# Whole j tiles up to eight late ones in column halves, and every attention weight on VectorE

### What does this kernel compute?

```python
def reference(x, adj, W, a):            # x 4096x64 f32, adj 4096x4096 int32 (0 or 1), W 64x64, a 128x1
    Wh = x @ W
    e = (Wh @ a[:64, 0])[:, None] + (Wh @ a[64:, 0])[None, :]
    e = leaky_relu(e, negative_slope=0.2)
    scores = where(adj > 0, e, -9e15)
    h = softmax(scores, axis=1) @ Wh
    y = x + elu(h)
    return (y - mean(y, -1)) / sqrt(var(y, -1) + 1e-5)
```

### Which lines change?

Node block 1 is no longer cut in two halves. Its first 24 j tiles are taken whole, like block 0 (loads 32 to 55). Its last eight are taken twice in column halves: loads 56 to 63 bring columns 0 to 255 of each quarter, loads 64 to 71 columns 256 to 511. So the first half of the columns is done after load 63 and its epilogue (part 2) falls in the last eight half loads; the sums of the other half are copied by ScalarE to SBUF and added back by TensorE through an identity matrix. r of node block 1 is kept in SBUF (`r_late`), moved to PSUM for loads 38 to 63, and read from SBUF in the others. VectorE makes all weights, one instruction to a load; GpSimd's part of them is gone. The weights W and a are the first transfer of SyncE's queue instead of one of ScalarE's. In the prologue Wh is made for all of the first half of the j tiles, and TensorE has four stretches of matmuls on ones, whose results nobody reads, instead of two. The tail's buffers are those of part 0, so it waits for part 0's store.

```diff
...
 PROBS = 4
 OWN = 4
-WARM = (5, 2)
+WARM = (5, 3, 3, 4)
+LATE = 8
+B_FROM = 2 * 32 - LATE
+C_FROM = B_FROM + LATE
+TOTAL = C_FROM + LATE
 A_LOADS = 32
-HALF_LOADS = 16
-B_FROM = A_LOADS
-C_FROM = A_LOADS + HALF_LOADS
-TOTAL = A_LOADS + 2 * HALF_LOADS
-SUM_BANKS = ((3, 4, 5), (0, 1, 2), (5, 6, 7))
-R_BANK = (0, 6, 3)
+SUM_BANKS = ((4, 5, 6), (0, 1, 2), (3, 4, 5))
+R_BANK = (0, 4)
 LOW, HIGH, DEN = range(3)
 SMALL = 3
 Z_BANKS = (6, 7)
-OWN_BANKS = (4, 5)
-SPARE = (6, 7)
-PARTS = ((0, 0, 8), (0, 8, 8), (1, 0, 8), (2, 0, 4), (2, 4, 4))
+WH_BANKS = (4, 5)
+SPARE = 7
+IDLE = 6
+PARTS = ((0, 0, 8), (0, 8, 8), (1, 0, 8), (1, 8, 4), (1, 12, 4))
 TAIL = (3, 4)
-TURN_AT = (33, 35, 49)
-DIVIDE_AT = (34, 37, 50)
-EXTEND_AT = (34, 37, 50)
-ADD_H_AT = (36, 40, 52)
-EXP_AT = (39, 42, 54)
-ADD_EXP_AT = (38, 41, 53)
-AVERAGE_AT = (39, 43, 54)
-CENTRE_AT = (41, 44, 55)
-SQUARE_AT = (45, 48, 59)
-SUM_SQ_AT = (44, 46, 58)
-SCALE_AT = (46, 49, 60)
-WH_AT = (None, 0, 3, 4)
-TURN_WH_AT = (0, 1, 4, 5)
-WEIGH_AT = (2, 6)
+TURN_AT = (34, 35, C_FROM + 1)
+DIVIDE_AT = (36, 37, C_FROM + 2)
+ADD_H_AT = (38, 40, C_FROM + 3)
+EXP_AT = (40, 41, C_FROM + 6)
+ADD_EXP_AT = (39, 41, C_FROM + 4)
+AVERAGE_AT = (41, 43, C_FROM + 5)
+SQUARE_AT = (46, 48, TOTAL - 1)
+SUM_SQ_AT = (45, 47, TOTAL - 1)
+WH_AT = (1, 4)
+TURN_WH_AT = (3, 6)
 SUM_X_AT = 8
 SPREAD_X_AT = 9
 MEAN_AT = 12
-R_B_AT = 24
-R_C_AT = 44
+R_AT = (15, 18, 21, 24)
+R_MOVE_AT = 38
+EARLY_AT = C_FROM + 2
...
-        r_own = sb("r_own", [P, BANK])
+        r_late = sb("r_late", [P, BLOCK])
...
-        capped = sb("capped", [P, 2, BANK])
-        edges = sb("edges", [P, 2, BANK])
...
         def by_part(name, *cols):
-            return [sb(f"{name}{p}", [P, tiles, *cols]) for p, (_, _, tiles) in enumerate(PARTS)]
+            of = [sb(f"{name}{p}", [P, tiles, *cols]) for p, (_, _, tiles) in enumerate(PARTS[:TAIL[0]])]
+            return of + [of[0][:, 0:4], of[0][:, 4:8]]
...
-            if n < B_FROM:
-                return 16 * (n // RING + 1)
-            return 16 * (B_FROM // RING) + 32 * ((n - B_FROM) // RING + 1)
-        def block_of(n):
-            return 0 if n < B_FROM else 1 if n < C_FROM else 2
-        def tiles_of(n):
-            if n < B_FROM:
-                return ((n, 0),)
-            pair = (n - B_FROM) % HALF_LOADS
-            return ((2 * pair, 0), (2 * pair + 1, HALF))
-        def dve_cols(t, n):
-            return t[:, 0:BLOCK - BANK] if n < B_FROM else t
+            return 16 * (n // RING + 1)
+        def tile_of(n):
+            return n if n < A_LOADS else n - A_LOADS if n < C_FROM else n - A_LOADS - LATE
+        def node_block(n):
+            return 0 if n < A_LOADS else 1
+        def sums_at(n):
+            return 0 if n < A_LOADS else 1 if n < C_FROM else 2
+        def cols_of(n):
+            return slice(0, BANK) if n < B_FROM else slice(0, BANK // 2) if n < C_FROM else slice(BANK // 2, BANK)
+        def held(t, n):
+            wide = cols_of(n).stop - cols_of(n).start
+            return t[:, 0:QUARTERS * wide].rearrange("p (c n) -> p c n", c=QUARTERS)
+        early = e_rows[:, :, :].rearrange("p h n -> p (h n)")[:, 0:3 * BANK // 2].rearrange("p (k n) -> p k n", k=3)
...
         @block.sync
         def _(sp):
+            sp.dma_start(weights_s[:, :], weights_in).then_inc(w_landed, 16)
             for w in range(2):
                 cols = slice(w * HALF, (w + 1) * HALF)
                 sp.dma_start(xt_s[:, cols], xt[:, cols]).then_inc(xt_landed[w], 16)
...
             sp.dma_start(xn_s[:, :], xn).then_inc(xn_landed, 16)
             for n in range(RING, TOTAL):
                 sp.wait_ge(mask_ready, masked(n - RING))
-                if RING < n < RING + B_FROM:
-                    sp.wait_ge(edges_ready, n - RING)
+                rows = adj[node_block(n), tile_of(n)]
                 if n < B_FROM:
-                    sp.dma_start(ring[:, n % RING, :], adj[0, n]).then_inc(adj_landed[n % RING], 16)
-                    continue
-                first = HALF // QUARTERS * (block_of(n) - 1)
-                for jt, at in tiles_of(n):
-                    sp.dma_start(ring[:, n % RING, at:at + HALF].rearrange("p (c n) -> p c n", c=QUARTERS),
-                                 adj[1, jt].rearrange("p (c n) -> p c n", c=QUARTERS)
-                                 [:, :, first:first + HALF // QUARTERS]).then_inc(adj_landed[n % RING], 16)
+                    sp.dma_start(ring[:, n % RING, :], rows).then_inc(adj_landed[n % RING], 16)
+                else:
+                    sp.dma_start(held(ring[:, n % RING, :], n),
+                                 rows.rearrange("p (c n) -> p c n", c=QUARTERS)[:, :, cols_of(n)])\
+                        .then_inc(adj_landed[n % RING], 16)
...
-            last_quarter = slice(BLOCK - BANK, BLOCK)
-            def cap(n):
-                if n >= 3:
-                    pool.wait_ge(own_probs_ready, n - 2)
-                pool.wait_ge(r_own_ready, 1)
-                pool.tensor_scalar(capped[:, n % 2, :], r_own[:, :], 1.0, q[:, n:n + 1], ALU.min, ALU.max)\
-                    .then_inc(capped_ready, 1)
-            def find_edges(n):
-                if n >= 3:
-                    pool.wait_ge(own_probs_ready, n - 2)
-                pool.wait_ge(adj_landed[n % RING], landed(n))
-                pool.tensor_scalar(edges[:, n % 2, :], ring[:, n % RING, last_quarter], 1.0, 0.0,
-                                   ALU.min, ALU.max).then_inc(edges_ready, 1)
-            def own_weights(n):
-                pool.wait_ge(capped_ready, n)
-                pool.wait_ge(edges_ready, n)
-                if n >= PROBS:
-                    pool.wait_ge(probs_used, n - PROBS + 1)
-                pool.tensor_tensor(probs[:, n % PROBS, last_quarter], capped[:, n % 2, :], edges[:, n % 2, :], ALU.mult)\
-                    .then_inc(own_probs_ready, 1)
-            def weigh(tiles, turned):
-                pool.wait_ge(wh_turned, turned)
+            def weigh(tiles):
                 pool.tensor_tensor(v[:, tiles, 0:D], v[:, tiles, 0:D],
                                    v[:, tiles, D:D + 1].to_broadcast([P, tiles.stop - tiles.start, D]),
                                    ALU.mult).then_inc(v_ready, 1)
...
             pool.wait_ge(small_ready, 1)
             pool.wait_ge(w_ready, 1)
-            pool.wait_ge(q_ready, 1)
-            cap(1)
-            find_edges(1)
-            for n in range(1, TOTAL):
-                if n + 1 < B_FROM:
-                    cap(n + 1)
-                    find_edges(n + 1)
-                if n < B_FROM:
-                    own_weights(n)
-                if n == WEIGH_AT[0]:
-                    weigh(slice(OWN, JH), 2)
-                if n == WEIGH_AT[1]:
-                    weigh(slice(JH, JT), 4)
-                if n == EXTEND_AT[0]:
-                    pool.wait_ge(edgeless_ready, 1)
-                    pool.wait_ge(xn_landed, 16)
-                for p in range(TAIL[0]):
-                    if n == EXTEND_AT[p]:
-                        extend_x(p)
-                    if n == CENTRE_AT[p]:
-                        centre(p)
-                    if n == SCALE_AT[p]:
-                        scale(p)
+            pool.wait_ge(first_turned, 2)
+            weigh(slice(OWN, JH))
+            pool.wait_ge(wh_turned, 2)
+            weigh(slice(JH, JT))
+            pool.wait_ge(edgeless_ready, 1)
+            pool.wait_ge(xn_landed, 16)
+            extend_x(0)
+            extend_x(1)
+            centre(0)
+            centre(1)
+            scale(0)
+            scale(1)
+            extend_x(2)
+            centre(2)
+            pool.wait_ge(y_stored[0], 16)
             for p in TAIL:
                 extend_x(p)
+            scale(2)
         @block.scalar
         def _(act):
-            act.dma_start(weights_s[:, :], weights_in).then_inc(w_landed, 16)
             def make_first_mask(rest):
                 act.wait_ge(rest_landed if rest else adj_landed[0], 16)
                 cols = slice(rest * HALF, (rest + 1) * HALF)
...
                 act.wait_ge(adj_landed[n % RING], landed(n))
                 if n >= MASKS:
                     act.wait_ge(probs_ready, n - MASKS + 1)
...
                 act.activation(e_rows[:, half, :], ps[:, Z_BANKS[half], :], ACT.Exp,
                                bias=bias_q[:, :], scale=1 - SLOPE).then_inc(e_ready, 1)
-            def keep_r():
-                act.wait_ge(r_ready, 4)
-                act.activation(r_own[:, :], banks[:, 7 * BANK:8 * BANK], ACT.Copy).then_inc(r_own_ready, 1)
+            def keep_r(c):
+                act.wait_ge(r_ready, QUARTERS + c + 1)
+                act.activation(r_late[:, c * BANK:(c + 1) * BANK], ps[:, SPARE, :], ACT.Copy).then_inc(r_kept, 1)
+            def move_r():
+                for p in (0, 1):
+                    act.wait_ge(dve_steps[p], TURN_HIGH)
+                act.wait_ge(r_kept, QUARTERS)
+                for c in range(QUARTERS):
```

(224 more changed lines are left out.)

17 lines of the change are left out of this document (3 added, 14 removed).

### Where does the old version spend its time?

One profiled execution on the slowest core, in us unless ns is written; L12 is line 12 of the kernel. 1 busy time (PEld: TensorE's weight loads), 2 busy tenths in 40 slices (PEclk: granted clock), 3 DMA queues, 4 the chain that ended last, 5 costly groups with the idle time before them and its releaser, 6 DMA issues.

```text
span 209.2 us, 5717 instructions
## 1 busy us (share of the span) xinstructions
PE 190.0 (91%) x2414; PEld 84.6 (40%) x2414; DVE 166.5 (80%) x200; ACT 121.1 (58%) x88; POOL 104.5 (50%) x123
## 2 busy tenths in 40 slices
PE   4959999999999999999999999899999999999900
PEld 4423423233332333323235554454565545556500
DVE  2268574998079977755879999999999999999494
ACT  2246581977238765555663567675776756953042
POOL 3004999999999999999721401015414001050040
PEclk9995899999999999999999999999999999999995
DMA  5999999999999999999999999999999999980001
GB/s 182 396 426 423 418 423 423 418 417 420 418 420 421 418 421 415 416 347 350 349 349 348 349 349 348 347 348 348 349 348 349 347 347 350 346 302 29 3 0 50
DMA packets 39865, 70.75 MB, mean 338 GB/s; under 512 B 1696, under 2 KB 34848, under 8 KB 35744
## 3 DMA queue, kind: packets, MB, share of 16 engines
q1 hardware_dynamic: 39696, 70.26, 92.9%
q10 hardware_dynamic: 144, 0.13, 0.2%
HBM read 69.34 MB, written 1.05 MB: 337 GB/s over the span
## 4 chain that ended last, share of the span: by engine, by line
PE 53%; DVE 28%; issue 10%; POOL 4%; DMA 2%; ACT 1%; DVEq 0%; POOLq 0%; ACTq 0%
PE ps L680 47%; DVE probs L449 19%; DMA weights_s<-in_weights 2%; PE ps L664 2%; PE ps L649 2%; POOL probs L305 1%; DVE h_s L496 1%; DVE xe_s L508 1%; DVE row_sum L513 1%; POOL edges L297 1%; POOL capped L289 1%; DVE xe_s L502 1%; DVE sq_sum L524 1%; PE ps L657 1%; DVE den_s L477 1%
## 5 line engine op out<-in xcount | busy, mean ns | idle before, releaser
L680 PE MATMUL ps<-probs,v 128*32 128x256 f32 (+1 forms) x2304 | 172.2, 454 | 3.1 <-DVE probs L449 2.6
L449 DVE SCALAR_TENSOR_TENSOR probs<-ps,q,mask 128x1024 f32<-128x1024 f32 (+1 forms) x95 | 132.9, 1448 | 10.3 <-PE ps L680 10.2
L377 ACT ACTIVATE mask<-ring 128x2048 bf16<-128x2048 int32 (+1 forms) x63 | 106.8, 1700 | 56.6 <-DVE probs L449 52.4
L680 PEld LDWEIGHTS ps<-probs,v 128*32 128x32 f32 x2304 | 75.4, 110 | 97.2 <-issue 49.1
L305 POOL TENSOR_TENSOR probs<-capped,edges 128x512 f32<-128x512 f32 x31 | 39.8, 1285 | 0.0
L289 POOL TENSOR_SCALAR capped<-r_own,q 128x512 f32<-128x512 f32 x31 | 21.9, 707 | 19.0 <-ACT r_own L387 16.3
L325 POOL TENSOR_TENSOR h_s<-xe_s,mean 128x512 f32<-128x512 f32 x3 | 3.1, 1043 | 34.2 <-DVE mean L515 34.2
L297 POOL TENSOR_SCALAR edges<-ring 128x512 f32<-128x512 int32 x31 | 19.0, 613 | 0.0
L316 POOL TENSOR_TENSOR xe_s<-edgeless,iso 128x512 f32<-128x512 f32 (+1 forms) x5 | 4.4, 871 | 27.3 <-DVE den L480 27.3
L330 POOL TENSOR_TENSOR rstd<-var,minus_half 128x8 f32<-128x8 f32 x3 | 5.0, 1651 | 14.6 <-DVE var L528 14.6
L391 ACT ACTIVATE exp_s<-h_s 128x512 f32<-128x512 f32 (+1 forms) x5 | 2.7, 535 | 10.0 <-DVE h_s L496 10.0
(11 more groups left out here) (72 smaller groups left out, 63.4 us busy)
## 6 DMA issues: line engine op xcount, KB each, us to landing
ring<-in_adj SPq DMA_DIRECT2D x66, 512.0 KB, 8.7
ring<-in_adj SPq DMA_DIRECT2D x31, 1024.0 KB, 12.2
xt_s<-in_xt SPq DMA_DIRECT2D x2, 512.0 KB, 5.0
xn_s<-in_xn SPq DMA_DIRECT2D x1, 1024.0 KB, 24.0
out<-h_s SPq DMA_DIRECT2D x3, 256.0 KB, 8.4
out<-h_s SPq DMA_DIRECT2D x2, 128.0 KB, 1.9
weights_s<-in_weights ACTq DMA_DIRECT2D x1, 129.0 KB, 4.7
```

The source lines that it names most:

```text
L377: act.activation(dve_cols(mask[:, n % MASKS, :], n), dve_cols(ring[:, n % RING, :], n), ACT.Relu)\
L449: made = dve.scalar_tensor_tensor(out=probs[:, n % PROBS, at:at + wide], in0=banks[:, R_BANK[blk] * BANK:R_BANK[blk] * BANK + wide], scala ...
L680: mm = pe.matmul(ps[quarter(c), SUM_BANKS[blk][part], 0:wide], v[:, jt, part * SQUARE:(part + 1) * SQUARE], probs[:, n % PROBS, at + c * w ...
```

### How fast was the old version?

| what | before |
|---|---|
| time, median of 3 runs | 211.0 us (210.92 to 211.66) |
| time of the profiled execution | 210.97 us |
| span of its profile | 209.2 us |
| TensorE busy | 190.0 us (91%) |
| VectorE busy | 166.5 us (80%) |
| ScalarE busy | 121.1 us (58%) |
| GpSimd busy | 104.5 us (50%) |
| mean granted clock of TensorE | 0.969 |
| HBM read | 69.34 MB |

### Did it help?

The edit cost 0.82% of the run time.

The changed kernel takes 212.36 us (median of 20 runs, 211.50 to 215.69) against 211.26 us for the kernel before in the same comparison: the ratio is 1.0082, with a 95% interval of 1.0051 to 1.0112. This ratio is of means, without the run of 215.69 us, the only one in the slow state; the medians lie 0.5% apart. So the kernel is slower by 0.5 to 0.8%, where 1.5% faster was forecast. The profiled execution took 214.58 us, with a span of 212.8 us; of the 20 spans the shortest is 209.7 us and the middle one 210.5 us, so the profiled one is among the long ones. In a second comparison the same kernel took 212.24 us against 211.01 (ratio 1.0050, 1.0022 to 1.0079), with a span of 209.8 us when profiled.

A forecast was written before the change was run, and what follows sets the result against it. TensorE was taken to bound the loop, with VectorE setting the pace in node block 1 before the change. The terms 211.0 - 2.5 - 2.5 + 3 were given as 208.0, then 207.8 us with some loss hidden; range 204.8 to 210.6.

The forecast's parts named there:

- The middle: Loop at TensorE's pace, VectorE making all weights: 2.5 us gained, 1 us lost in the epilogues of parts 0 and 1.
- The weights for 2048 columns: VectorE's weights, one instruction to a load: about 2.3 us, under TensorE's 2.65 us and less than two of 1274 ns.
- The sum: Whole kernel: 211.0 - 2.5 - 2.5 + 3, given as 208.0 us, then 207.8 as some lost time hides in the lead.
- The lead: Middle: three loads of lead, nearly used up by the epilogues of parts 0 and 1, about 5.5 us each.
- The pace: TensorE in the loop: 2.65 us for one load of a whole j tile, from 272 weight loads in 30.00 us.
- The start: Prologue and load 0 (4.52 us): clock held up, weights earlier, one of three Wh products out of the loop; 2.5 us gained.
- The last half loads: Last eight half loads, with part 2's epilogue of about 5.5 us and a lead of two such loads: about 3 us lost.
- The tail: After TensorE's end at 198.54 us: the 10.76 us behind it stay as they were.
- The way in which it could end slower: 2048-column weights at 2.6 us or more leave VectorE no slack, both epilogues stand in the path: 214 us; chance of slower 0.11.

### Why was the prediction wrong?

The forecast was 207.8 us, 3.2 less than before; the kernel takes about 1.1 us more than before (212.36 against 211.26). **Main cause:** VectorE, which now makes every weight, came to the epilogues of node block 0 with a lead over TensorE of two loads instead of three, and was then blocked by GpSimd inside them. With ScalarE's four copies of r moved well behind TensorE's spreads, the kernel took 209.95 us instead of 212.24; with GpSimd's additions of x moved ahead of the epilogues (and a constant in place of the mark of isolated nodes), 209.46; with both, 207.49 us, where the kernel before took 211.29 in the same comparison. That is 1.6% less by the ratio (four runs, 1.0 to 2.1%) and near what was forecast, but in part by luck: the start gained more than its term, and the spreads of r and the end cost more.

**The middle was to run at TensorE's pace, with 1 us lost to the epilogues and 2.5 us gained: this step failed.** The weights for 2048 columns were sized rightly (2.3 us expected, 2342 ns measured). But from load 13 to the merge of the early sums behind load 66 TensorE took 135.1 us, against 133.3 for as many columns before (an estimate from 2.59 us a load): 1.8 us lost instead of 2.5 gained. Behind load 42 the gain was there (some 3.7 us); from load 13 to load 42 it took 84.1 us instead of 78.6. Of these 5.5 us, 2.6 are waits for weights, 4.8 us against 2.2 before, and 2.9 are spreads of r. Three things make this up. The sum had 1 us for the first two together and nothing for the third:

- *The lead was taken to be three loads, and was one less.* ScalarE copies each quarter of r out of one spare PSUM bank, in its queue of masks. It stood there before TensorE had made the spread, waited 12.5 us in four waits, and made no masks meanwhile. VectorE waited for masks behind each copy, 7.9 us in the same trace. Nothing of this shows on TensorE while it happens, for TensorE lives off the lead; it is paid twelve loads later, when the epilogues need the lead. With the copies placed three masks later the waits fell to 0.7 us, TensorE's gaps at loads 36 and 37 (0.61 and 1.18 us) went, and the stretch from load 13 to the merge was 2.6 us shorter.
- *GpSimd and VectorE blocked each other.* An addition on GpSimd of 128x512 took 1.29 us while VectorE read r from PSUM, as before the change. It took 3.2 us in the middle, and 2.15 in the last half loads, while VectorE read r from SBUF; behind it VectorE's division took 1.78 instead of 0.68 us and an operation of 0.17 us took 0.79. With the additions moved to where VectorE reads r from PSUM, all were back (1.30, 0.69 and 0.17 us). This cost 2.0 us in the middle and 1.1 us in the last half loads. The Trainium skill, in "SBUF — State Buffer", section "Who interferes with whom", says that a VectorE instruction with two SBUF inputs contends with a GpSimd instruction that reads SBUF, and that with at most one SBUF input, outside the modes that use two ports, it does not. For the weights and the division the traces agree. The operation of 0.17 us has one SBUF input and was held up too; whether it ran in such a mode no run here shows. So the move of r from PSUM to SBUF for loads 32 to 37 is what lets the two collide as far as the traces compare; no run kept r in PSUM there with the additions in place.
- *The spreads of r became dearer.* TensorE spread r in pairs of half quarters, 0.63 us a pair; now it spreads four whole quarters alone, 1.05 us each, because only one bank is free. That is 4.2 against 2.5 us in the whole loop, and 4.2 against 1.3 up to load 42, where only two of the four pairs lay. With three of the four left out the kernel took 2.9 us less, so a spread is paid in full. The two of a pair come from different groups of partitions and go to different banks, and in the prologue of the changed kernel two whole quarters of this kind took 1.13 us together, no more than one alone (1.12 us busy). The Trainium skill, in "TensorEngine Tiling (Array Packing)", section "Gotcha 1: PSUM Pressure", says that different row tiles cannot access the same PSUM bank at once; no run here put a pair into one bank.

**The pace and the sum were misread too.** A load of 2.65 us came from a count of weight loads in a window; the timeline of the same kernel has 12 loads in 31.11 us, 2.59 each. And 211.0 - 2.5 - 2.5 + 3 is 209.0, not 208.0: by its own terms the forecast was 208.8 us.

**The start was to bring 2.5 us: right in direction, too small.** Up to load 13 the kernel gained 2.7 us in one trace and 5.7 in the other. Load 0 fell from 4.52 to 2.78 us; the granted clock over it was 0.65 before and 1.00 after, and between 10 and 20 us it rose from 0.77 to 1.00. In the first of the two traces TensorE waits 2.17 us for the second transfer of `xt`, which the other does not. Which part of the change in the prologue brought how much, and whether the new order of the transfers makes that wait, was not tried.

**The last half loads and the tail were to cost 3 us: mis-sized.** They cost 4.6 us against the kernel before (21.9 us from the merge to the end, against an estimate of 17.3 for as much work and its tail). 1.1 us of this is the block between GpSimd and VectorE again, which went with the moved additions; a second meeting, of GpSimd's centring of part 2 with two weights, stretched these by some 0.7 us and stayed in every run. The tail, taken as unchanged, grew too, from 10.7 us behind TensorE's end to 11.6: a VectorE operation of 0.17 us in it takes 0.94 and ends with GpSimd's last operation on part 2, which before the change was done long before the tail. The merge of the early sums, 1.5 us on TensorE that the sum had left out, is no cause: without it the stretch from load 42 to the end took 72.95 us against 72.92.

**The way in which it could end slower, weights of 2.6 us or more, did not come about.** The kernel ended slower with weights of 2.34 us. The slack in VectorE's rate was there, but the rate was not what ran out.

### What carries over to other kernels?

An engine's share of busy time says nothing of its lead. Where a pipeline lives on buffers, look for in-order waits of every engine that feeds it, also far ahead of the place where the lead is needed, and put a helper's copy where its input is sure to be there: five masks behind the spread instead of two was worth 2.3 us. Before moving an operand from PSUM to SBUF, look at what GpSimd does beside the instruction that reads it.

### What did the runs show of the hardware?

- A GpSimd addition of 128x512 with its inputs in SBUF takes 1.29 us beside VectorE weights with one tensor input in SBUF and one in PSUM. Beside ones with both in SBUF it takes 3.2 us where the weights have 2048 columns, and 2.15 where they have 1024; a VectorE instruction of 0.68 us that meets it takes 1.78.
- Two products of 32 rows by 256 columns, from different groups of partitions and into two banks, take 0.63 us together, and one of 512 columns alone takes 1.05 us: as many columns, two thirds more time. Two of 512 columns, from different groups and into two banks, are busy for 1.13 us together.
- The second half of `xt` (512 KB) landed 5.0 us after its issue in one execution of the changed kernel and 7.9 us in another, and TensorE waited 2.17 us for it in the second. The two spans differ by 3.0 us, while all that came behind load 13 repeated to some hundredths.
